# Products of ones by ones on TensorE while the first rows load

## The edit

TensorE gets two batches of products of the constant tile of ones with itself, each 128 x 128 x 128 in float32, into the first 128 columns of bank 7. Nothing reads them: later products to that bank start anew. The first 8 stand ahead of the attention weights' turns and wait only for the tile of ones (the second of the constants that GpSimd writes). The other 5 stand between these turns and the first turn of normalised rows. No other engine's program changes.

```diff
         @block.tensor
         def _(eng):
+            def idle_products(count):
+                for _ in range(count):
+                    eng.matmul(bank(7)[:, 0:P], ones[:, :], ones[:, :], start=True, stop=True)
+
+            eng.wait_ge(consts, 2)
+            idle_products(8)
             eng.wait_ge(consts, N_CONST)
             eng.wait_ge(w_attn, 3 * 16)
...
             def step(i, odd, first, second, third, fourth):
                 if i == -1:
+                    idle_products(5)
                     xn_turn(0)
                     eng.wait_ge(w_vecs, 6 * 16)
```

## What the kernel has to compute

```python
x = x + attention(layernorm(x))      # one score product of 128 columns per sequence, softmax, values, projection + bias
x = x + ffn(layernorm(x))            # 16 experts of 128 hidden units, routed to the best 4, weighted sum
x = x + ssm(layernorm(x))            # in-projection, conv of 4 taps, silu, scan with decay, gate, out-projection
x = x + ffn(layernorm(x))            # the same expert weights again
# attention, for one sequence xn (512 x 128):
q, k, v = split(xn @ w_qkv.T)
probs = softmax(q @ k.T / sqrt(8))
out = swapaxes(probs @ v) reshaped to rows, @ w_proj.T + b_proj
```

## The kernel as it stood

| | |
|---|---|
| time, median of 3 runs | 727.11 us (726.46 to 727.13) |
| the profiled execution's own time | 728.14 us |
| its span | 726.4 us |
| TensorE products (PE), busy | 707.4 us (97%) |
| TensorE weight loads (PEld), busy | 575.9 us (79%) |
| VectorE (DVE), busy | 625.1 us (86%) |
| ScalarE (ACT), busy | 574.9 us (79%) |
| GpSimd (POOL), busy | 240.9 us (33%) |

### Profiler output for the unedited kernel

One profiled execution on the slowest core, in us unless ns is written; L12 is line 12 of the kernel. 1 busy time (PEld: TensorE's weight loads), 2 busy tenths in 40 slices (PEclk: granted clock), 3 DMA queues, 4 the chain that ended last, 5 costly groups with the idle time before them and its releaser, 6 DMA issues.

```text
span 726.4 us, 13037 instructions
## 1 busy us (share of the span) xinstructions
PE 707.4 (97%) x3800; PEld 575.9 (79%) x3800; DVE 625.1 (86%) x1503; ACT 574.9 (79%) x1097; POOL 240.9 (33%) x389
## 2 busy tenths in 40 slices
PE   6899999999999999999999999999999999999998
PEld 4678788788788877778888888888868887887886
DVE  3678887999999989967689899899889989998996
ACT  2676777988988899777777777777778889888885
POOL 1355464000003200015757767767660000610000
PEclk9999999999999999999999999999999999999999
DMA  8000012655455445400000000000165555555661
GB/s 254 25 2 3 5 37 73 225 182 180 174 180 191 169 175 179 147 0 2 1 1 1 4 3 1 9 4 1 32 201 189 175 194 193 205 190 168 224 193 56
DMA packets 29380, 77.19 MB, mean 106 GB/s; under 512 B 4899, under 2 KB 9726, under 8 KB 29310
## 3 DMA queue, kind: packets, MB, share of 16 engines
q1 hardware_dynamic: 28980, 76.29, 31.0%
q10 hardware_dynamic: 330, 0.08, 0.0%
HBM read 73.73 MB, written 2.62 MB: 105 GB/s over the span
## 4 chain that ended last, share of the span: by engine, by line
PE 49%; DVE 2%; issue 1%; POOL 1%; ACT 1%; DVEq 0%; POOLq 0%; ACTq 0%
PE ps L1685 4%; PE ps L1687 4%; PE ps L1686 4%; PE ps L1717 4%; PE ps L1718 4%; PE ps L1719 4%; PE ps L1933 3%; PE ps L1739 3%; PE ps L1740 3%; PE ps L1741 3%; PE ps L1956 2%; PE ps L1991 2%; PE ps L1942 2%; PE ps L1968 1%; PE ps L1948 1%
## 5 line engine op out<-in xcount | busy, mean ns | idle before, releaser
L711 ACT ACTIVATE s_ring<-ps,b1T 128x512 f32<-128x512 f32 x256 | 171.3, 687 | 36.3 <-PE ps L1719 35.0
L1182 DVE SCALAR_TENSOR_TENSOR s_ring<-s_ring,top_col,r_all 128x1024 f32<-128x1024 f32 x128 | 165.7, 1295 | 19.6 <-ACT s_ring L711 18.8
L1194 DVE TENSOR_TENSOR s_lo<-s_ring,s_hi 128x1024 fp32r<-128x1024 f32 x126 | 153.4, 1218 | 1.9 <-ACT s_hi L717 1.9
L717 ACT ACTIVATE s_hi<-s_ring 128x1024 fp32r<-128x1024 f32 x128 | 135.1, 1055 | 9.1 <-DVE s_ring L1182 8.2
L1685 PE MATMUL ps<-s_hi,w_hi 128*128 128x512 f32 x256 | 101.7, 397 | 2.2 <-DVE s_lo L1194 2.1
L1717 PE MATMUL ps<-ffn_hi,w_hi 128*128 128x512 f32 x256 | 103.6, 405 | 0.2 <-ACT s_ring L711 0.2
L1687 PE MATMUL ps<-s_hi,w_lo 128*128 128x512 f32 x256 | 101.3, 396 | 0.0
L1719 PE MATMUL ps<-ffn_hi,w_lo 128*128 128x512 f32 x256 | 101.1, 395 | 0.0
L1718 PE MATMUL ps<-ffn_lo,w_hi 128*128 128x512 f32 x256 | 101.1, 395 | 0.0
L1686 PE MATMUL ps<-s_lo,w_hi 128*128 128x512 f32 x256 | 100.8, 394 | 0.0
L1685 PEld LDWEIGHTS ps<-s_hi,w_hi 128*128 128x128 f32 x256 | 48.1, 188 | 16.6 <-DVE s_lo L1194 5.6
(11 more groups left out here) (265 smaller groups left out, 1550.9 us busy)
## 6 DMA issues: line engine op xcount, KB each, us to landing
r_all<-route_dram SPq DMA_DIRECT2D x128, 512.0 KB, 3.9
out_dram<-X SPq DMA_DIRECT2D x7, 256.0 KB, 4.6
X<-in_L_attn_a_x_dram SPq DMA_DIRECT2D x1, 1536.0 KB, 9.3
rows_f<-route_dram SPq DMA_DIRECT2D x48, 32.0 KB, 3.0
w_rows<-in_L_ffn_mlp_w_dram SPq DMA_DIRECT2D x1, 1024.0 KB, 7.9
route_dram<-route_cols SPq DMA_DIRECT2D x64, 8.0 KB, 1.5
X<-in_L_attn_a_x_dram SPq DMA_DIRECT2D x2, 256.0 KB, 5.6
ssm_rows<-in_L_attn_b_W_in_dram SPq DMA_DIRECT2D x1, 384.0 KB
```

Of the source, the lines that this page charges most:

```text
L711: eng.activation(s_ring[q % NR][:, e % 2, :], h_bank(F, b, e), ACT.Silu, bias=b1T[:, e:e + 1], scale=ALPHA).then_inc(F["act"], 1)
L717: eng.activation(s_hi[q % NR][:, :, :], s_ring[q % NR][:, :, :], ACT.Copy).then_inc(F["hi"], 1)
L1182: eng.scalar_tensor_tensor(out=s_ring[q % NR][:, :, :], in0=s_ring[q % NR][:, :, :], scalar=top_col[:, 0:1], in1=r_all[q % NR][:, :, :], o ...
L1194: eng.tensor_tensor(s_lo[q % NR][:, :, :], s_ring[q % NR][:, :, :], s_hi[q % NR][:, :, :].bitcast(F32), ALU.subtract).then_inc(F["lo"], 1)
```

## Expected

The prediction took TensorE's in-order chain in the first 16 us, at half rate, as the bound. Queries 1.05, values 0.85, vector product and weight turns 0.6 sum to 2.5 us, giving 724.6 us; it predicted 724.7 us, range 723.8 to 726.2.

## Measured

Change in run time: -0.2%.

| | before | after |
|---|---|---|
| time, median of 22 runs each | 727.74 us (726.46 to 729.86) | 726.58 us (724.51 to 727.96) |
| the profiled execution's own time | 728.14 us | 726.52 us |
| its span | 726.4 us | 724.8 us |

The ratio is 0.998, 95% interval 0.9972 to 0.9988: faster by 1.2 us in the medians, less than half of the 2.5 us forecast, and above the predicted range (723.8 to 726.2 us).

A forecast was written before the change was run, and what follows sets the result against it.

The forecast's parts named there:

- The first products run at half rate, and unbroken work ahead of them lets it rise by about 8 us: TensorE's first 16 us: 1.2 GHz until about 15 us; with added work from 1.14 us, full rate by about 8 us.
- The early saving is 2.5 us: From the vector product at 9.44 us to the first scores at 15.47 us, faster TensorE products save 2.5 us in sum.
- the vector row: Awaited before the vector product, which still starts at 9.44 us, so the faster row turns bring nothing.
- queries and values: Products ahead of the first scores: at full rate queries give back 1.05 us and values 0.85 us.
- the vector product and the eight weight turns: Ahead of the first scores, about 2.05 us: give back nearly half, less what overlap hides, 0.6 us.
- The added products cost little: At the start, they fill TensorE's waits for the weights and the first normalised rows; no size given.
- The stages behind wait for engines, so the shift should reach the end: After the first scores: no later memory transfer holds the scores, so the whole 2.5 us reaches the end: 724.6 us.
- The strongest other way: the rate rises late, 726.5 us: At the start, five half-rate products, some 0.48 us each, push the first row turns past 8.04 us; no separate chance.

## Afterwards

### Why the prediction was wrong, and which steps held

The main cause: the early products do bring TensorE's full rate forward, but in about half of the runs (12 of 22, by their mean granted clock) the clock falls back to half after a wait of 2.27 us, some 17 us into the kernel, and this gives back 1.4 to 1.7 us of the gain. The median lies between the runs that keep the gain and those that lose most of it. A smaller part of the miss is the base: the forecast of 724.7 us started from 727.11 us, the median of three runs, and the median of 22 is 727.74. The saving itself was forecast at 2.4 to 2.5 us and measured at 1.2.

- *The first products run at half rate, and unbroken work ahead of them lets it rise by about 8 us.* Right in direction. In the profile the query product fell from 2.07 to 1.13 us and the values from 1.91 to 1.06. The moment was less sure than said. By the first entry in each trace's list of granted-clock stretches, the rate rose at 7.02 and 6.26 us in two profiles of the change (15.39 us in the kernel before). With the same eight products at 1.20 us it rose at 5.00 us in the profile without the five, and only at 10.47 us in one with more products in two later waits.
- *The early saving is 2.5 us.* For a run whose rate rises early the term was near, by errors that offset each other and some luck. The first scores came 3.30 us earlier in the profile after (12.17 for 15.47 us). Of this, 0.46 us is the vector row, which landed sooner in this run (its product started at 8.98 for 9.44 us); no run ties that to the change. From that product to the scores 2.84 us were saved: by the starts of the products, 1.7 us in queries and values (1.9 forecast) and 1.1 us in the vector product and the eight weight turns (0.6 forecast). Where the rate rose last, with three more products ahead of the vector product, the scores came only 1.55 us earlier (13.92 us). Over the runs with a mean clock of 0.999 or more, the change is worth 1.9 us on one chip (725.80 against 727.74) and 2.0 on another (726.23 against 728.24), so some 0.5 us is missing without a fall; a late rise in some of these runs would do that, but no profile of the change shows one.
- *The added products cost little.* They did where the rate rose among them: the row turns started at 7.85 instead of 8.04 us. Where it did not, the five lasted 2.50 us and pushed the row turns to 8.6 or 8.7 us.
- *The stages behind wait for engines, so the shift should reach the end.* This is the step that failed. It took the work behind to be the same, only sooner. TensorE's wait for VectorE ahead of the third weight turns of sequence 1 was as long as before, 2.27 us, and the lead at its end was 3.25 us. Then the granted clock read 0.50 from 20.75 to 24.00 us, three groups took 1.68 us more, and the lead was 1.59 us, as it was at the end (span 724.8 for 726.4 us). That the wait does it is shown by filling it. With 7 more products there the kernel took 725.82 us, 2.8 us under before on its chip. One of seven runs had a low clock, and in its profile the fall came ahead of the queries, not at the filled wait. The change alone had 12 of 22 such runs, and 6 of 12 on another chip. With a second wait filled too, ahead of the vector product, none of seven runs had a low clock, and the time was 0.86 us under the change alone on the same chip. The intervals of those two times overlap, so the share of low-clock runs carries the proof (1 of 14 filled, 18 of 34 not). The fill alone, without the early products, changed nothing (ratio 0.9995, 0.9985 to 1.0005).
- *The strongest other way: the rate rises late, 726.5 us.* The time, 726.58 us, is nearly the one named, but by coincidence: in both profiles of the change the rate rose early and fell later.

The two batches are not equal parts. The eight products alone gave no clear gain (ratio 0.9993, 0.998 to 1.0005): in the profile the rate rose at 5.00 us and fell after the wait of 2.17 us for the normalised rows, and all 12 runs had a clock of 0.993 to 0.998. The five alone gave 0.9 us (ratio 0.998, 0.9967 to 0.9994), and only one of 12 runs had a low clock.

What stays open: why a wait of the same length lets the clock fall in one run and not in the next, and why the kernel before, with the same wait, has a low clock in only 8 of 48 runs. The program is the same in the runs of one kernel; transfers landed at different times from profile to profile, and the state of the chip at the kernel's start may differ too. No run here parts the two. The Trainium skill, "TensorE: Matmul & The Clock Gate", Part 1, "The HAM clock gate", says that the window in which the chip watches TensorE's activity does not reset when a kernel starts, and that the same kernel shows a different number of slow products by the phase at its start. The traces agree that the rise varies: 7.02 and 6.26 us in two profiles of the same changed kernel. That the phase is the reason, no run here shows.

### What to carry to other kernels

Products that only keep TensorE busy were worth their place here, where its first real work runs at half rate. But read on past the start: the next wait, of some 2 us, took most of the gain back in half of the runs, and a batch there held it. Before you add up a saving from one profile, look whether the clock that it rests on is the same in every run: the mean granted clock of each run, listed beside its time, split these runs into two groups that a median hides. It tells of falls only: with the five products alone five runs took 725.5 to 726.0 us and seven 727.6 to 728.7, and 11 of the 12 had a clock of 1.000. And a row of granted clock at 1.00 does not show the half rate of a kernel's beginning; the durations of equal products do.

### What the runs showed of the hardware

- The granted clock read 1.00 in the first 15 us of the kernel before, while the queries took 2.07 us there and 1.02 us later. The trace's list of granted-clock stretches has its first entry at 15.39 us, and the views show 1.00 ahead of it. From the first fall on, the reading and the durations agree (0.50 with 1.92 us for 1.06).
- A wait of TensorE of 2.27 us was followed by a stretch at 0.50 in two profiles (20.75 to 24.00 us in one) and by none in the profiles of the kernel before and of the five products alone. Waits of 1.78 us for a transfer and of 2.17 us for the normalised rows were each followed by a fall too (0.56 from 10.25 to 13.50 us, 0.51 from 8.25 to 14.75 us).
- The transfer of the vector row, which the prediction took as fixed at 9.44 us, let its product start at 8.98 us in the profile of the change and at 10.43 us in that with the later wait filled.
